# Four graph layers: additive terms written into PSUM by VectorE, layer 2 products taken before the norm

**Profiler page.** The page is one execution under the profiler, slowest core; times in us unless marked ns, Lnnn a source line. Parts: engine busy times, 40 slices in busy tenths (PEclk is TensorE's granted clock), DMA queues, the critical chain, the costliest instruction groups (busy, mean ns, idle before and its releaser), DMA issues. The chain is left out here.

```text
span 1499.5 us, 42062 instructions
## 1 busy us (share of the span) xinstructions
PE 1430.9 (95%) x13644; PEld 1106.6 (74%) x13644; DVE 1203.4 (80%) x3394; ACT 1294.9 (86%) x4801; POOL 549.3 (37%) x889
## 2 busy tenths in 40 slices
PE   2799999999999999999999999999999999999974
PEld 1577787777788777778877777877777787777752
DVE  3668778888888888888888888888888888888864
ACT  1977999999999999989999999999999999997674
POOL 1023334333333433343443334344333434434522
PEclk9999999999999999999999999999999999999996
DMA  3101100111110111111011111101111100110000
GB/s 112 30 29 30 30 10 21 37 37 37 36 37 9 30 37 37 37 36 37 5 34 37 37 37 36 29 10 37 37 37 37 37 22 17 37 37 16 8 15 22
DMA packets 24290, 47.02 MB, mean 31 GB/s; under 512 B 3337, under 2 KB 3338, under 8 KB 23946
## 3 DMA queue, kind: packets, MB, share of 16 engines
q1 hardware_dynamic: 24074, 44.33, 9.7%
HBM read 35.93 MB, written 8.39 MB: 30 GB/s over the span
## 5 line engine op out<-in xcount | busy, mean ns | idle before, releaser
L1010 ACT ACTIVATE e<-sc,nm 128x128 f32<-128x128 f32 x1024 | 398.5, 402 | 30.6 <-PE B L493 23.9
L1363 DVE SCALAR_TENSOR_TENSOR sc<-an,rowb,B 128x512 f32<-128x512 f32 x256 | 187.6, 742 | 86.6 <-PE B L535 62.2
L493 PE MATMUL B<-ident,e 128*128 128x128 f32 x1536 | 223.5, 278 | 17.7 <-ACT e L1177 9.8
L493 PEld LDWEIGHTS B<-ident,e 128*128 128x128 f32 x1536 | 175.8, 142 | 67.0 <-issue 45.7
L1010 ACT ACTIVATION_READ_ACCUMULATOR e<-sc,nm 128x1 f32 x1024 | 205.3, 200 | 0.0
L1177 ACT ACTIVATE e<-l,nm 128x128 f32<-128x128 f32 x512 | 202.3, 431 | 2.2 <-DVE nm L1605 2.2
L378 POOL TENSOR_TENSOR veps<-meanv,eps 128x4 f32<-128x4 f32 x128 | 26.5, 207 | 453.0 <-DVE meanv L1330 453.0
L1019 ACT ACTIVATE pT<-B 128x512 f32<-128x512 f32 x256 | 148.9, 597 | 40.7 <-PE B L493 40.4
L1371 DVE TENSOR_REDUCE nm<-sc 128x4 f32<-128x512 f32 x256 | 172.9, 676 | 4.3
L1166 ACT ACTIVATE l<-B,h 128x128 f32<-128x128 f32 x512 | 146.8, 385 | 7.8 <-PE B L788 6.7
L381 POOL TENSOR_TENSOR rstd<-veps,neghalf 128x4 f32<-128x4 f32 x128 | 129.8, 1014 | 10.2 <-POOL veps L378 0.2
(11 more groups left out here) (200 smaller groups left out, 3578.5 us busy)
## 6 DMA issues: line engine op xcount, KB each, us to landing
xt<-in_x_t SPq DMA_DIRECT2D x32, 256.0 KB, 3.1
an<-in_adj_n SPq DMA_DIRECT2D x32, 256.0 KB, 2.7
xn<-in_x_n SPq DMA_DIRECT2D x32, 256.0 KB, 2.8
at<-in_adj_t SPq DMA_DIRECT2D x32, 256.0 KB, 3.8
out_x<-xo SPq DMA_DIRECT2D x32, 256.0 KB, 3.9
wm<-in_mats SPq DMA_DIRECT2D x1, 1472.0 KB, 6.6
wm<-in_mats SPq DMA_DIRECT2D x1, 832.0 KB, 4.6
att<-in_att SPq DMA_DIRECT2D x8, 0.1 KB
```

The costliest lines, as they stand in the source:

```text
L493: last = nc.tensor.transpose(g(dst, b), g(src, b), ident[:, :])
L1010: last = fn(g(e0[:, h % 2, :], b), g(sc0[:, h % 2, :], b), ACT.Exp, bias=nm0[:, h % 2, b:b + 1], accum_out=sum0[s % 2][:, b, head(h):head( ...
L1363: v.scalar_tensor_tensor(out=sc0[:, h % 2, :], in0=an[s % 2][:, :], scalar=we[:, head(h):head(h) + 1], in1=bank[:, :], op0=ALU.mult, op1=A ...
```

**Timings so far.**

| quantity | before |
|---|---|
| time, median of 3 runs | 1500.85 us (1499.32 to 1501.31) |
| profiled execution, its own time | 1501.25 us |
| span in its profile | 1499.5 us |
| TensorE busy (PE) | 1430.9 us, 95% |
| TensorE weight loads (PEld) | 1106.6 us, 74% |
| ScalarE busy (ACT) | 1294.9 us, 86% |
| VectorE busy (DVE) | 1203.4 us, 80% |
| GpSimd busy (POOL) | 549.3 us, 37% |
| DMA | 47.02 MB, mean 31 GB/s |

**Task.**

```python
# layer 0: attention with 8 heads of 16 features; the edge value is a bias and a mask
scores = einsum('bhid,bhjd->bhij', q, k) / sqrt(16) + edge * W_e[h]
attn   = softmax(where(adj, scores, -inf)); out = (attn @ v) @ W_o.T
# layer 1: two convolutions (1 tap, 17 taps) with batch norms, distances, a gated unit
h = relu(bn1(conv1(x))); x_conv = relu(bn2(conv17(h)) + x)
A = exp(-dist(s)) * adj; x_nmp = A @ relu(x @ w_msg.T + b_msg)
r = sigmoid(gi_r + gh_r); z = sigmoid(gi_z + gh_z); n = tanh(gi_n + r * gh_n)
out = (1 - z) * n + z * x
# layer 2: attention whose logits are e[i] + f[j] + a_b
h = x @ W_w.T + W_b; u = adj * exp(h @ a1 [:, None] + h @ a2 [None, :] + a_b)
out = (u / sum(u)) @ h
# layer 3: attention with 4 heads, leaky logits and a mask
e = leaky_relu(e_i[:, None] + e_j[None, :], 0.2); attn = softmax(where(adj > 0, e, -9e15))
out = attn @ h
x = layernorm(x + layer(x))      # after each of the four
```

**Change tried.**

- Layer 0: VectorE writes edge term plus mask into the PSUM bank of each head (`seed_edges`), and the product of queries and keys accumulates onto it. The eight mask products of a group are gone. The row maximum and the exponentials read the bank.
- Layer 1: the shared convolution sums are written into the bank in which the remaining taps accumulate, and `conv_sum` is gone. The part r * gh_n of the new state is written into the bank of gi_n, and `add_in` is gone. ScalarE reads both banks.
- Layer 2: the weights are centred by the mean of their rows in the prologue, the products are taken from yT, and the row scale of the norm is applied in `hidden_bias`. The transpose of x2 and its copy are gone.
- Layer 3: the source term e_i comes in through the second product of `logits3` (GpSimd prepares `eim`), so that one leaky activation covers four heads, and the projection has 128 columns in place of 132.
- The order of the pieces on all engines, the banks and the conditions on which they are reused are others; the prologue is rearranged, with fewer and merged weight loads. On TensorE a step reaches from group t - 9 to group t - 15, where it reached from t - 2 to t - 8.

```diff
-STEPS = GROUPS + 9
+STEPS = GROUPS + 16
...
-        sc0 = sb("sc0", [128, 2, W])
-        nm0 = sb("nm0", [128, 2, GB])
+        nm0 = sb("nm0", [128, 4, GB])
...
-                    last = pool.tensor_scalar(ejm[:, h, :], ejw[:, :], mid_h[:, h:h + 1], 1.0, ALU.mult, ALU.mult)
+                    pool.tensor_scalar(ejm[:, h, :], ejw[:, :], mid_t[:, h:h + 1], mid_i[:, h:h + 1], ALU.mult, ALU.add)
+                for b in range(GB):
+                    last = pool.tensor_scalar(eim[:, b, :], ejw[:, :], src_t[:, b:b + 1], src_i[:, b:b + 1], ALU.mult, ALU.add)
...
+            pe.wait_ge(q["pro_read"], 1)
+            pe.wait_ge(q["const_set"], 2)
+            for i in range(8):
+                last = mm(B[i][:, :], identb[:, :], identb[:, :].unsqueeze(1).broadcast_to([128, GB, N]),
+                          start=True, stop=True)
+            last.then_inc(q["banks_set"], 1)
...
-            def scores(s, e, banks, users0, users1, users2, users3):
-
-                if not live(s):
-                    return
-                freed(pe, s, users0)
-                freed(pe, s, users1)
-                freed(pe, s, users2)
-                freed(pe, s, users3)
-                pe.wait_ge(q["mask0_ready"], s + 1)
-                for j in range(4):
-                    mm(banks[j][:, :], identb[:, :], mask0[:, :], start=True, stop=False, skip_group_check=True)
+            def scores(s, e, banks):
+
+                if not live(s):
+                    return
                 pe.wait_ge(q["qT_ready"], s + 1)
                 pe.wait_ge(q[f"kh{e}_ready"], s + 1)
+                pe.wait_ge(q["seed_done"], H0 * s + 4 * e + 4)
...
-            def conv_own(s, part, bank, users=()):
+            def conv_own(s, part, bank):
+
                 if not live(s):
                     return
                 if part == 0:
-                    freed(pe, s, users)
                     pe.wait_ge(q["x2_ready"], s + 1)
-                    products(bank, 0, xd[:, 1], [tap(4 * c + 1) for c in range(4)], start=True)
+                    pe.wait_ge(q["v2_done"], s + 1)
+                    products(bank, 0, xd[:, 1], [tap(4 * c + 1) for c in range(4)])
...
-            def gate_in(s, bank, users):
-                if not live(s):
-                    return
-                freed(pe, s, users)
+            def gate_in(s, bank):
+
+                if not live(s):
+                    return
+                pe.wait_ge(q["g1_done"], s + 1)
                 pe.wait_ge(q["nmT_ready"], s + 1)
                 pe.wait_ge(q["xc_ready"], s + 1)
-                gate(bank, [(WIC, xcT), (WIN, nmT)], 2, "gin_ps")
+                gate(bank, [(WIC, xcT), (WIN, nmT)], 2, "gin_ps", onto=True)
...
-            def x2_T(s, bank, users):
-                if not live(s):
-                    return
-                freed(pe, s, users)
-                pe.wait_ge(ln_out[1], s + 1)
-                transpose4(bank, x2).then_inc(q["x2t_ps"], 1)
-
             def hidden2(s, banks, users, users_too):
                 if not live(s):
                     return
                 freed(pe, s, users)
                 freed(pe, s, users_too)
-                pe.wait_ge(q["x2T_ready"], s + 1)
+                pe.wait_ge(q["y_done"], s + 1)
                 for b in range(GB):
                     c = (b % 2) * HC
-                    last = mm(banks[b // 2][:, c:c + HC], g(x2T, b), l2w[:, :], start=True, stop=True)
+                    last = mm(banks[b // 2][:, c:c + HC], g(yT, b), l2w[:, :], start=True, stop=True)
...
-            def hidden3(s, banks, users, users_too):
-                if not live(s):
-                    return
-                freed(pe, s, users)
-                freed(pe, s, users_too)
+            def hidden3(s, bank, users):
+                if not live(s):
+                    return
+                freed(pe, s, users)
                 pe.wait_ge(q["x3T_ready"], s + 1)
                 for b in range(GB):
-                    dst = banks[0][:, b * GC:(b + 1) * GC] if b < GB - 1 else banks[1][:, 0:GC]
-                    last = mm(dst, g(x3T, b), l3w[:, :], start=True, stop=True)
+                    last = mm(g(bank, b), g(x3T, b), wm[:, WL3:WL3 + N], start=(b == 0), stop=True, skip_group_check=True)
...
-                mm(bank[:, :], ind[:, b, :], ejm[:, :, :], start=False, stop=True).then_inc(q["e3_ps"], 1)
+                mm(bank[:, :], eim[:, b, :], ejm[:, :, :], start=False, stop=True).then_inc(q["e3_ps"], 1)
...
+                scores(t - 10, 1, (B[5], B[2], B[4], B[7]))
...
+                scores(t - 9, 0, (B[5], B[3], B[0], B[1]))
...
-            def exps(s, h):
+            def exps(s, h, bank):
                 if not live(s):
                     return
                 wait(act, q["tr_ps"], H0 * s + h - 1)
@@ -1007,7 +992,7 @@
                     wait(act, q["rec_done"], s - 1)
                 act.wait_ge(q["nm_ready"], H0 * s + h + 1)
                 for b in range(GB):
-                    last = fn(g(e0[:, h % 2, :], b), g(sc0[:, h % 2, :], b), ACT.Exp, bias=nm0[:, h % 2, b:b + 1],
+                    last = fn(g(e0[:, h % 2, :], b), g(bank, b), ACT.Exp, bias=nm0[:, h % 4, b:b + 1],
...
-            def conv_relu(s):
+            def conv_relu(s, bank):
                 if not live(s):
                     return
                 wait(act, q["r_ps"], s)
                 wait(act, q["z_ps"], s)
                 wait(act, q["gin_ps"], s)
-                act.wait_ge(q["u_done"], s + 1)
-                fn(xcT[:, :], u1[:, :], ACT.Relu, bias=bnb[:, 1:2]).then_inc(q["xc_ready"], 1)
+                act.wait_ge(q["c2_ps"], s + 1)
+                fn(xcT[:, :], bank[:, :], ACT.Relu, bias=bnb[:, 1:2]).then_inc(q["xc_ready"], 1)
...
-            def tanh_n(s):
+            def tanh_n(s, bank):
                 if not live(s):
                     return
                 wait(act, q["zn_done"], s)
-                act.wait_ge(q["g2_done"], s + 1)
-                fn(nT[:, :], gn[:, :], ACT.Tanh, bias=col[:, C_BIN:C_BIN + 1]).then_inc(q["n_ready"], 1)
-
-            def keep_x2(s, bank):
-                if not live(s):
-                    return
-                wait(act, q["h2_ps"], s)
-                act.wait_ge(q["x2t_ps"], s + 1)
-                fn(x2T[:, :], bank[:, :], ACT.Copy).then_inc(q["x2T_ready"], 1)
+                act.wait_ge(q["gin_ps"], s + 1)
+                fn(nT[:, :], bank[:, :], ACT.Tanh, bias=col[:, C_BIN:C_BIN + 1]).then_inc(q["n_ready"], 1)
...
-            def keep_h3(s, banks):
+            def keep_h3(s, bank):
                 if not live(s):
                     return
                 wait(act, q["pv3_ps"], s)
-                wait(act, q["l3_done"], GB * s)
                 act.wait_ge(q["h3_ps"], s + 1)
-                fn(h3[:, 0:GB - 1, :].rearrange("p b c -> p (b c)"), banks[0][:, 0:(GB - 1) * GC], ACT.Copy)
-                fn(h3[:, GB - 1, :], banks[1][:, 0:GC], ACT.Copy).then_inc(q["h3_ready"], 1)
+                fn(h3[:, :], bank[:, :], ACT.Copy).then_inc(q["h3_ready"], 1)
...
-                if b == 0:
-                    act.wait_ge(q["h3_ready"], s + 1)
                 wait(act, q["exp3_done"], GB * s + b - 1)
                 act.wait_ge(q["e3_ps"], GB * s + b + 1)
-                for h in range(H3):
-                    last = fn(g(l3[:, b % 2, :], h), g(bank, h), ACT.Prelu, bias=h3[:, b, N + h:N + h + 1], alpha=SLOPE)
-                last.then_inc(q["l3_done"], 1)
+                fn(l3[:, b % 2, :], bank[:, :], ACT.Prelu, alpha=SLOPE).then_inc(q["l3_done"], 1)
...
+            v.tensor_reduce(rmean[:, :], wm[:, WL2N:WL2N + N], AX, ALU.add).then_inc(q["small_set"], 1)
+            dve.wait_ge(q["small_set"], 4)
+            v.tensor_scalar(rmean[:, :], rmean[:, :], 1.0 / N, None, ALU.mult).then_inc(q["small_set"], 1)
+            dve.wait_ge(q["small_set"], 5)
+            v.tensor_scalar(wcen[:, :], wm[:, WL2N:WL2N + N], rmean[:, :], None, ALU.subtract).then_inc(q["wcen_set"], 1)
...
-            def add_edges(s, h, bank):
-                if not live(s):
-                    return
+            def seed_edges(s, h, bank, users):
+
+                if not live(s):
+                    return
+                freed(dve, s, users)
                 if h == 0:
-                    dve.wait_ge(loaded_an[s % 2], landed(s))
-                wait(dve, q["exp_done"], H0 * s + h - 1)
-                dve.wait_ge(q["qk_ps"], H0 * s + h + 1)
-                v.scalar_tensor_tensor(out=sc0[:, h % 2, :], in0=an[s % 2][:, :], scalar=we[:, head(h):head(h) + 1],
-                                       in1=bank[:, :], op0=ALU.mult, op1=ALU.add).then_inc(q["sc_ready"], 1)
-
-            def row_max(s, h):
-                if not live(s):
-                    return
-                wait(dve, q["exp_done"], H0 * s + h - 1)
-                dve.wait_ge(q["sc_ready"], H0 * s + h + 1)
-                v.tensor_reduce(nm0[:, h % 2, :], per(sc0[:, h % 2, :]), AX, ALU.max, negate=True)\
```

(168 more changed lines are left out.)

698 lines of the change are left out of this document (321 added, 377 removed), and 3 rows, old and new, of the table last.

**Estimate beforehand.** TensorE was taken to bound the kernel: 1500.85 us less 87.0 us of removed work and 7.5 us of idle time gives 1406 us, and 20 us of new waits make 1426 us, range 1400 to 1464 us.

**Outcome.** The kernel now needs 4.7% less time.

| quantity | before | after |
|---|---|---|
| time, median | 1501.08 us (1499.32 to 1501.66, 4 runs) | 1430.13 us (1429.21 to 1432.08, 4 runs) |
| ratio to before | 1 | 0.9531, 95% interval 0.9514 to 0.9547 |
| span in the profile | 1499.5 us | 1430.3 us |
| TensorE busy | 1430.9 us | 1352.1 us |
| ScalarE busy | 1294.9 us | 1188.4 us |

What follows compares the result with a forecast made beforehand.

Steps and rivals of the forecast that it cites:

- The removed work: On TensorE, 256 mask products (67.4 us) and 128 transposes of x2 (19.6 us) go, together 87.0 us.
- The idle time of 7.5 us: TensorE's idle time just before the removed mask products and transposes goes too or moves: 5.2 us and a third of 6.8 us.
- The new waits: TensorE waits now and then for seeded and freed banks, held longer: 20 us, about 0.6 us in each group.
- ScalarE's lighter work: Leaky activations fall from 146.8 to some 83 us, the x2T copy (21.7 us) goes; ScalarE nears 1205 us, not the bound.
- The way to the other side: Longer bank hold chains VectorE, TensorE and ScalarE: 3.5 us idle in 32 groups, 112 us, about 1520 us; chance of slower 0.07.

**Why the prediction was right, and which of its terms were off.**

The time was forecast at 1426 us and measured at 1430.13 us, so the forecast and its direction hold, and so does its mechanism: less work for TensorE, which bounds the kernel. That the sum came out within 5 us is in part luck, as its terms were off in opposite directions, and one condition was told only in passing.

**Main cause.** TensorE bounds the kernel in the middle of the run, before and after, and the change takes eight mask products and four transposes from it in each of the 32 groups. When the work of the eight mask products was put back onto TensorE in the new kernel, as products of zeros and with nothing else changed, the kernel took 1493.9 us in one run, so about 64 of the 71 us were gone again. When four more products of a group were left out of the new kernel, the distance from one group to the next fell by 0.85 us, and these products had occupied 0.86 us.

**The removed work was taken as 87.0 us and is 75.2 us.** The forecast summed the busy times of the groups of instructions, 67.4 us for 256 mask products and 19.6 us for 128 transposes, 263 and 153 ns each. Such a busy time holds the tails of the pipelined records too. By the distance from one start to the next, mask products take 1.91 us and the transposes 0.44 us in each group of graphs, and (1.91 + 0.44) x 32 = 75.2 us. The Trainium skill warns of the measure in Perfetto Trace Analysis, section Identifying the Most-Contended Engine: matmul busy time does not tell well how close TensorE is to its limit, because its instructions are pipelined. This trace agrees: between 600 and 1000 us it showed the old kernel's TensorE busy for 399.92 of 400 us, and yet outside the removed work a group needed 41.57 us of it before and 41.25 us after, though hardly anything else was taken from TensorE.

**The idle time of 7.5 us that was credited beside it** was no gain of its own. In the old kernel the waits ahead of these products do not occur between 200 and 1400 us. They belong to the first and last groups.

**The new waits were taken as 20 us and are 13 us in the middle.** The forecast blamed the banks, which VectorE now holds from its write of edge term and mask (the seed) on. VectorE does wait for freed banks with its seeds, 19.0 us in the whole run, but the wait of TensorE that the trace shows in each group is for the last seed of a half of the heads, and what stands ahead of that seed is other work: GpSimd's reciprocal root, VectorE's normalisation of x3, then the seed and then the scores. TensorE loses 0.40 us in each group by it, 12.8 us in 32 groups. The forecast also had no term for small stalls and trimmed products in other places, of which the new order has 0.32 us less in a group, 10 us in all. So 12 us too much for the products and 7.5 us of idle credit stand against 7 us too much for the wait and these 10 us.

**Start and end were left out of the sum.** In the middle a group takes 2.27 us less, which would be 72.6 us for 32 groups, and the spans differ by 69.2 us. The first convolution starts 9.2 us earlier, what follows the last one takes 5.6 us more, and the last two distances between groups do not shrink. The fill runs in part at half the clock in both kernels. In the new one the granted clock was 0.50 of full speed (1.2 GHz) between 20 and 40 us, after TensorE had stood idle for 9.40 us ahead of the first scores, waiting for the seeds. For the old one the profile gives 0.95 there, but its records are as slow: four mask products that start at 30.69 us took 1.89 us, against 1.03 us for four in the middle. So the slow fill did not come with the change.

**ScalarE's lighter work is part of the gain.** The forecast put ScalarE at about 1205 us (measured 1188.4 us) and concluded that it doesn't take over. That holds, but it was told as reassurance, and the runs show that it carries weight. With six more copies on ScalarE in each group, which bring it to 1268.1 us, and TensorE's work unchanged, the new kernel took 1458.7 us, 29 us more, and the largest of TensorE's new waits was for copies of probabilities by ScalarE. Whether the sum of that work or the places of the copies in ScalarE's order did it was not separated. With 22 us more of leaky activations on ScalarE the new kernel took 1431.2 us, so those fitted in for nothing. The old kernel with only its mask products left out took 1472.9 us in one run, 27 us less than before, where their slots were 61 us. With its leaky activations merged as well it took 1461.2 us. In the old order, then, the removal alone brings less than half, and ScalarE's lighter work 12 us more. About 23 us stayed away, though ScalarE was down to 359.18 of 400 us, and one of the waits that stayed is again for a copy of probabilities. The new kernel, with its other order and banks, does not lose these 23 us. Which of its changes does it stays open.

**The way to the other side,** TensorE idle for 3.5 us in each group through the longer hold of the banks, did not come about: the wait is 0.40 us.

**What to carry to other kernels.**

- Price a piece of pipelined TensorE work by the distance between starts in the timeline, not by its group's busy time: here it was 2.35 us in a group and not 2.72 us. An engine shown as 100% busy can still hold small stalls.
- Work taken from the bounding engine is worth its slot only where the next engine can follow. With ScalarE busy for 93 to 94% of the time, more than half of the gain was lost to waits in the old order and 29 us came back in the new one; at 89 to 91% in the new order nothing could be seen of it. So count what the change does to the second engine as part of the gain. Its busy share alone does not decide, though: in the old order at 90% over a third of the removed slots (23 of 61 us) was still lost, in part to a wait for one late piece of ScalarE.
- A term moved into PSUM ahead of the products puts the engine that writes it in front of TensorE. Where that write stands in its engine's order, and what comes ahead of it, decides on the wait.

**What the runs showed of the hardware.**

- **A bias column costs ScalarE time.** The leaky activation of 128x128 from PSUM took 385 ns with a bias from a column and 296 ns without, 89 ns less. The Trainium skill has about 93 ns for each such pointer operand (ScalarE: Activation LUTs, section What ACT_TABLE_LOAD costs), and these runs agree. The two figures come from kernels of different order.
- **VectorE's mask pass took twice as long beside GpSimd.** The pass of layer 0 (128x512, float32 to bfloat16) took 396 ns in the mean in the old kernel and 880 ns in the new, where in the middle of the run it starts while GpSimd is in a product of two tiles:

```profile
713.37 1.27 POOL L451 TENSOR_TENSOR zx<-zplus,x1T 128x512 f32<-128x512 f32 x1 [0.17 <-POOL zminus L443]
713.96 0.97 DVE L1335 TENSOR_SCALAR mask<-an 128x512 bf16<-128x512 f32 x1
```

  The pass ends 0.29 us after GpSimd's instruction (714.93 against 714.64). Among the first groups of the same kernel, with no GpSimd instruction beside it, it took 0.42 us (at 94.51 us). In the kernel with six more ScalarE copies GpSimd's product, 1.28 us long, begins 0.11 us ahead of the pass, and the pass took 1.46 us and again ended 0.29 us after it. So the pass waits for GpSimd's instruction to end. In the Trainium skill, SBUF — State Buffer, section Who interferes with whom, tells of a port pair that the two share as an exclusive lock, which a `tensor_scalar` of VectorE in a two-port mode can need. These times agree with it, though no trace shows the mode.
- **Records can be missing in a pattern.** Of 128 second products of the logits of layer 3 the trace of the new kernel has 39, while all 128 weight loads are there:

```profile
L791 PEld LDWEIGHTS B<-ejm,eim x128: 95/98/151, 153.1 to 1408.1; 128*128 128x128 bf16 x128
L791 PE MATMUL B<-ejm,eim x39: 377/378/634, 155.5 to 1408.4; 128*128 128x512 bf16 x39
```

  Where one is missing, the next start comes at least 0.43 us after the first product's and not 0.22 us. Part of TensorE's 4.7 idle us between 600 and 1000 us is such products, so its idle time overstates its waits.
